# Expert weights travel in the scattered rows: weighting and finite tests move from the combines into the experts' stages

## The diff under test

- The row's two unused numbers now hold INVERSE (one over the sum of the chosen pair, or, in ffn1, probability times kept) and SECOND (the exponential of the second expert). The dispatch of rows waits for them as well. Two small instructions per turn of the two-expert gates are gone; in gnn0's last turn and in att3 the gates stand ahead of the places.
- In the experts' stages VectorE makes each row's share when it sets the targets. In ffn0 and ffn3 the copy out of the bank becomes a multiplication by the share, of the same size.
- In ffn1 the results take three steps: VectorE adds b2 (`biased_rows`), ScalarE weights (`weigh`), VectorE tests and replaces (`tests`, `replaced`), the last two for the quad two before. `set_targets`, which lets the next rows be loaded, stands in the third tile's place in place of the first's.
- The combines only add: no ScalarE work, one add of 128x512 for the second expert, no tests.
- A power of 128x64 on GpSimd moves from ffn0's combine to its experts' stage.

```diff
+TOKEN, FIRST, INVERSE, SECOND = range(D, ROW)
...
-            v.reciprocal(self.pair[:], self.pair[:]).then_inc(self.pair_inv, 1)
-            v.wait_ge(self.pair_inv, now)
-            v.tensor_scalar(r.gate[0][:, at], self.pair[:], 1.0, None, ALU.mult)
-            v.tensor_tensor(r.gate[1][:, at], self.second[:], self.pair[:], ALU.mult).then_inc(self.routed, 1)
+            v.reciprocal(row[:, :, INVERSE], self.pair[:]).then_inc(self.routed, 1)
...
         g.wait_ge(self.slots_ready, done)
+        g.wait_ge(self.routed, done)
         g.wait_ge(self.h_ready, done)
...
+                if name == "ffn0":
+                    g.tensor_scalar(c.norm[:], c.norm[:], 1e-6, None, ALU.add).then_inc(degrees_ready, 1)
+                    g.wait_ge(degrees_ready, 1)
+                    g.tensor_tensor(c.norm[:], c.norm[:], c.minus_half[:], ALU.pow)
                 every_turn(g, scatter, QUADS)
...
                     v.wait_ge(other_ready, now)
-                    v.scalar_tensor_tensor(other[:], other[:], float(TOKENS), rows_in[par][:, :, D], ALU.mult, ALU.add).then_inc(token_ready, 1)
+                    if m.top > 1:
+                        v.scalar_tensor_tensor(share[par][:], other[:], 0.5, rows_in[par][:, :, SECOND], ALU.is_lt, ALU.max).then_inc(larger, 1)
+                        v.wait_ge(larger, now)
+                        v.tensor_tensor(share[par][:], share[par][:], rows_in[par][:, :, INVERSE], ALU.mult)
+                    else:
+                        v.tensor_scalar(share[par][:], rows_in[par][:, :, INVERSE], 1.0, None, ALU.mult)
+                    v.scalar_tensor_tensor(token[:], other[:], float(TOKENS), rows_in[par][:, :, TOKEN], ALU.mult, ALU.add).then_inc(token_ready, 1)
...
-                    if m.gated:
-                        ins = v.tensor_copy(rows_out[par][:], y)
...
+                    v.tensor_tensor(rows_out[par][:], y, share[par][:, :, None].broadcast_to([P, Q, D]), ALU.mult).then_inc(y_ready, 1)
+
+                def biased_rows(q, par):
+
+                    experts = quad_experts(v, q)
+                    wait_past(v, y_ready, q)
+                    v.wait_ge(y_ps, (q + 1) * Q)
...
+                    for k in range(Q):
+                        ins = v.tensor_tensor(biased[:, k:k + 1, :], y[:, k:k + 1, :], b2[:, ds(experts[k], 1), :], ALU.add)
+                    ins.then_inc(biased_ready, 1)
+
+                def tests(q, par):
+
+                    wait_past(v, scattered[par], 8 * Q * (q - par))
+                    v.wait_ge(targets_set, q + 1)
+                    v.tensor_scalar(scatter_at[par][:], targets[:, ds(q * Q, Q)], 0.0, None, ALU.add)
+                    v.wait_ge(weighted, q + 1)
+                    v.tensor_scalar(lowest[:], biased[:], -FLT_MAX, -1e4, ALU.is_lt, ALU.mult)
+                    v.tensor_scalar(rows_out[par][:], biased[:], FLT_MAX, 1e4, ALU.is_gt, ALU.mult)
+                    v.tensor_scalar(finite[:], biased[:], 0.0, 0.0, ALU.mult, ALU.is_equal).then_inc(tested, 1)
+
+                def replaced(q, par):
+                    v.wait_ge(tested, q * 2 + 1)
+                    then(v, v.tensor_tensor(rows_out[par][:], rows_out[par][:], lowest[:], ALU.add), tested, q * 2 + 2)
+                    hold(v, c)
+                    v.copy_predicated(rows_out[par][:], finite[:].bitcast(I32), biased[:]).then_inc(y_ready, 1)
...
-                        if k == 0:
-                            set_targets(q, par)
-                        if k == 3 and not first:
-                            results(q - 1, 1 - par)
+                        if m.gated:
+                            if k == 0:
+                                set_targets(q, par)
+                            if k == 3 and not first:
+                                results(q - 1, 1 - par)
+                        else:
+                            two = not (isinstance(q, int) and q < 2)
+                            if k == 1 and two:
+                                tests(q - 2, par)
+                            if k == 2:
+                                set_targets(q, par)
+                            if k == 3:
+                                if two:
+                                    replaced(q - 2, par)
+                                if not first:
+                                    biased_rows(q - 1, 1 - par)
...
-                results(QUADS - 1, 1)
+                if m.gated:
+                    results(QUADS - 1, 1)
+                else:
+                    tests(QUADS - 2, 0)
+                    replaced(QUADS - 2, 0)
+                    biased_rows(QUADS - 1, 1)
+                    tests(QUADS - 1, 1)
+                    replaced(QUADS - 1, 1)
...
+                def weigh(q, par):
+                    a.wait_ge(biased_ready, q + 1)
+                    for k in range(Q):
+                        ins = a.activation(biased[:, k, :], biased[:, k, :], ACT.Copy, scale=share[par][:, k:k + 1])
+                    ins.then_inc(weighted, 1)
...
+                        if not m.gated and k == 0 and not (isinstance(q, int) and q < 2):
+                            weigh(q - 2, par)
...
-                        wait_past(pe, y_ready, q - 1)
+                        wait_past(pe, y_ready if m.gated else biased_ready, q - 1)
...
-                    v.wait_ge(weighted, t + 1)
+                    v.wait_ge(loaded[par], 16 * m.top * (t // DEEP + 1))
                     acc = y[par][0]
-                    if m.capacity:
...
-                        v.tensor_scalar(instead[:], acc[:], FLT_MAX, 1e4, ALU.is_gt, ALU.mult)
-                        v.tensor_scalar(lowest[:], acc[:], -FLT_MAX, -1e4, ALU.is_lt, ALU.mult)
-                        v.tensor_scalar(finite[:], acc[:], 0.0, 0.0, ALU.mult, ALU.is_equal).then_inc(nan_fix, 1)
...
-                        for k in range(TT):
-                            ins = v.scalar_tensor_tensor(acc[:, k, :], y[par][1][:, k, :], r.gate[1][:, ds(t * TT + k, 1)],
-                                                         acc[:, k, :], ALU.mult, ALU.add)
-                        then(v, ins, summed, t + 1)
+                    if m.top > 1:
+                        then(v, v.tensor_tensor(acc[:], acc[:], y[par][1][:], ALU.add), summed, t + 1)
                     then(v, v.tensor_tensor(c.X[:, rows_, :], c.X[:, rows_, :], acc[:], ALU.add), used, t + 1)
...
-                    for k in range(TT):
-                        ins = a.activation(y[par][0][:, k, :], y[par][0][:, k, :], ACT.Copy, scale=r.gate[0][:, ds(t * TT + k, 1)])
-                    ins.then_inc(weighted, 1)
```

More of the change, by code:

```diff
@@ L475, in turn @@
                     if not first:
-                        route.vector_gates(v, t - 1, before)
+                        route.vector_gates(v, t - 1, 1 - par, before)
                     if first:
@@ L494, in _ @@
                 route.vector_chosen(v, TURNS - 1, TURNS)
+                route.vector_gates(v, TURNS - 1, 1, TURNS)
                 route.vector_places(v, TURNS - 1, 1, TURNS)
-                route.vector_gates(v, TURNS - 1, TURNS)
             @block.scalar
@@ L549, in turn @@
                     if not first:
-                        route.scalar_exp(a, t - 1)
+                        route.scalar_exp(a, t - 1, 1 - par)
                     a.wait_ge(r_ps, t + 1)
@@ L558, in _ @@
                 route.scalar_hT(a, TURNS - 1)
-                route.scalar_exp(a, TURNS - 1)
+                route.scalar_exp(a, TURNS - 1, 1)
             @block.tensor
@@ L725, in sb @@
         return ctx.enter_context(nc.sbuf_tensor(f"{name}_{n}", shape, dt))
-    r.gate = [sb(f"gate{k}", [P, TILES]) for k in range(m.top)]
     r.used = sb("used", [P, m.count])
@@ L781, in __init__ @@
         self.chosen = sb("chosen", [P, TT, E], BF16)[:] if m.top > 1 else self.hot[:, 0, :, :]
-        self.key, self.second, self.second_no, self.den, self.pair = (sb(n, [P, TT]) for n in "key second second_no den pair".split())
+        self.key, self.second_no, self.den, self.pair = (sb(n, [P, TT]) for n in "key second_no den pair".split())
         self.by_expert = sb("by_expert", [P, E])
@@ L896, in vector_chosen, with vector_gates @@
         v.tensor_reduce(self.by_expert[:], self.chosen.rearrange("p k e -> p e k"), AX.X, ALU.add).then_inc(self.counted, 1)
-    def vector_gates(self, v, t, now):
-        m, r = self.m, self.r
-        at = ds(t * TT, TT)
+    def vector_gates(self, v, t, par, now):
+        m, row = self.m, self.h[par]
         v.wait_ge(self.exp_ready, now)
@@ L905, in vector_gates @@
         if m.top > 1:
-            v.tensor_scalar(self.pair[:], self.second[:], 1.0, None, ALU.add).then_inc(self.pair_sum, 1)
+            v.tensor_scalar(self.pair[:], row[:, :, SECOND], 1.0, None, ALU.add).then_inc(self.pair_sum, 1)
             v.wait_ge(self.pair_sum, now)
@@ L935, in vector_places @@
             v.wait_ge(self.pair_inv, now)
```

(84 more changed lines are left out.)

## The computation

```python
# ffn0: 16 experts, hidden 256, two per token (ffn3: 8 experts, hidden 341, same idea, 1e-9 in the sum)
probs = softmax(x @ gate_w + gate_b)
top_probs, top_idx = top_k(probs, 2)
top_probs = top_probs / sum(top_probs)
y = sum over the two experts of top_probs * ((silu(x @ w1[e]) * (x @ w2[e])) @ w3[e])

# ffn1: 8 experts, hidden 512, one per token, with a capacity
idx = argmax(probs); prb = probs[idx]
kept = pos < C                      # pos: the token's place in its expert's list
hmid = relu(buf @ w1[e] + b1[e])
ybuf = hmid @ w2[e] + b2[e]
y = ybuf[idx, pos] * (prb * kept)
y = nan_to_num(y, nan=0.0, posinf=10000.0, neginf=-10000.0)

x = x + y
```

## Where the time went without the edit

| what | value |
|---|---|
| median of three runs | 3140.63 us |
| the profiled execution's own time | 3142.59 us |
| its span | 3140.8 us |
| busy: TensorE, VectorE, ScalarE, GpSimd | 2546.1, 2240.0, 1730.4, 873.3 us |
| combine of ffn1, one test of 128x512 (three per turn, starts 0.34 us apart) | 0.42 us |
| combine of ffn1, sum of the two tests; predicated copy | 0.69; 0.73 us |
| a turn's four statistics (ffn0 and ffn1) | 0.87 us |
| combine of ffn0, four weighted adds, then the add to X | 1.12, then 0.69 us |
| ScalarE weighting a turn's four tiles | 1.28 us |
| experts of ffn1, from 1060 to 1170 us: scatters of results, VectorE idle in all | 54 (13.5 quads), 36.3 us |
| experts of ffn1, VectorE copies results from the bank, adding b2, per quad | 1.28 us |

### One profiled run, no edit

The page is one execution under the profiler, slowest core; times in us unless marked ns, Lnnn a source line. Parts: engine busy times, 40 slices in busy tenths (PEclk is TensorE's granted clock), DMA queues, the critical chain, the costliest instruction groups (busy, mean ns, idle before and its releaser), DMA issues. The chain is left out here.

```text
span 3140.8 us, 68405 instructions
## 1 busy us (share of the span) xinstructions
PE 2546.1 (81%) x19578; PEld 2064.2 (66%) x19578; DVE 2240.0 (71%) x6587; ACT 1730.4 (55%) x5002; POOL 873.3 (28%) x863
## 2 busy tenths in 40 slices
PE   5899995995476990669999999799996888759992
PEld 4677774995375890546777877466663555559992
DVE  5777774665776567568888886699995788745555
ACT  2344433664574552646566564577774787636664
POOL 0233333665154340500100011000001244534442
PEclk9899997998687995779999999899998999869996
DMA  5111112333421222400000000000001000012225
GB/s 200 47 58 60 53 47 62 86 85 107 156 73 59 56 61 60 160 20 1 1 0 0 0 1 1 30 28 20 20 20 63 11 27 26 30 52 63 61 62 180
DMA packets 142561, 168.73 MB, mean 54 GB/s; under 512 B 19920, under 2 KB 118224, under 8 KB 141776
## 3 DMA queue, kind: packets, MB, share of 16 engines
q1 hardware_dynamic: 116688, 118.67, 12.5%
q0 software_dynamic: 21504, 44.74, 4.2%
q10 hardware_dynamic: 4224, 3.59, 0.4%
HBM read 115.87 MB, written 51.05 MB: 53 GB/s over the span
## 5 line engine op out<-in xcount | busy, mean ns | idle before, releaser
L1220 POOL DMA_INDIRECT y_rows<-ffn_e_rows_out,ffn_e_scatter_at x352 | 339.8, 965 | 383.9 <-DVE ffn_e_rows_out L1248 216.6
L1362 PE MATMUL bank<-ffn_e_xT,ffn_e_mine 128*128 128x128 f32 x3360 | 439.1, 278 | 2.2 <-ACT ffn_e_xT L1294 1.4
L1362 PEld LDWEIGHTS bank<-ffn_e_xT,ffn_e_mine 128*128 128x128 f32 x3360 | 409.7, 195 | 3.4 <-ACT ffn_e_xT L1294 2.2
L744 POOL DMA_INDIRECT sorted_rows<-ffn_rows,ffn_slot x320 | 315.3, 985 | 280.8 <-issue 268.1
L1296 ACT ACTIVATE ffn_e_mine<-constants 128x512 f32 (+1 forms) x352 | 250.2, 712 | 113.1 <-issue 65.1
L1268 DVE TENSOR_TENSOR ffn_e_hid<-ffn_e_act,bank 128x256 f32<-128x256 f32 (+1 forms) x280 | 136.0, 486 | 222.6 <-ACT ffn_e_act L1322 181.3
L1372 PE MATMUL bank<-ffn_e_mine,ffn_e_hid 128*128 128x128 f32 x1968 | 278.0, 276 | 2.7 <-DVE ffn_e_hid L1272 2.4
L2701 ACT ACTIVATE gnn_prob<-bank,gnn_low 128x256 f32<-128x256 f32 x512 | 203.4, 500 | 107.3 <-DVE gnn_low L2615 107.3
L1372 PEld LDWEIGHTS bank<-ffn_e_mine,ffn_e_hid 128*128 128x128 f32 x1968 | 247.6, 192 | 5.5 <-DVE ffn_e_hid L1272 5.1
L1322 ACT ACTIVATE ffn_e_act<-bank 128x256 f32<-128x256 f32 (+1 forms) x280 | 120.9, 432 | 106.2 <-PE bank L1362 105.4
L2615 DVE TENSOR_REDUCE gnn_low<-bank 128x2 f32<-128x512 f32 x256 | 158.9, 682 | 24.1 <-PE bank L2800 21.3
(11 more groups left out here) (509 smaller groups left out, 6416.8 us busy)
## 6 DMA issues: line engine op xcount, KB each, us to landing
g_adj<-in_adjT SPq DMA_DIRECT2D x48, 512.0 KB, 3.9
ffn_e_rows_in<-sorted_rows SPq DMA_DIRECT2D x346, 66.0 KB
ffn_c_y<-y_rows SPq DMA_DIRECT2D x80, 256.0 KB, 3.0
g_adj_rows<-in_adj SPq DMA_DIRECT2D x16, 512.0 KB, 4.2
gnn_adj<-in_adjT SPq DMA_DIRECT2D x16, 512.0 KB, 3.9
constants<-in_ffn SPq DMA_DIRECT2D x1, 6281.0 KB, 22.3
y_rows<-ffn_e_rows_out,ffn_e_scatter_at POOLq DMA_INDIRECT x352, 2.2
constants<-in_ffn SPq DMA_DIRECT2D x1, 5204.0 KB, 16.3
```

The costliest lines, as they stand in the source:

```text
L744: eng.indirect_dma_start(c.sorted_rows, bass.IndirectOffsetOnAxis(r.slot[par][:, k, j:j + 1], 0), r.rows[par][:, j, :], None).then_inc(r.d ...
L1220: g.indirect_dma_start(c.y_rows, bass.IndirectOffsetOnAxis(scatter_at[par][:, k:k + 1], 0), rows_out[par][:, k, :], None).then_inc(scatter ...
L1362: ins = pe.matmul(chunk(part, ch), chunk(weights[:, i * HALF:(i + 1) * HALF], ch), x, start=True, stop=True)
```

## Forecast, written ahead of the run

VectorE was taken to bound ffn1's combine and, after the change, its experts in TensorE's place. Terms -42 - 8 - 3 + 16 + 7 + 2 = -28 us, -25 with late loads: 3115 us, between 3098 and 3132.

## Measured

About level: a run takes 0.44% more time than it did.

The kernel after the change takes 3156.15 us (median of 8 runs, 3150.84 to 3158.66) against 3141.82 us before in the same session. The ratio is 1.0044, 95% interval 1.0033 to 1.0055: slower by 14 us. The profiled execution has a span of 3156.3 us, at the same mean granted clock as before (0.91).

The account below looks back on a forecast made before the run.

Parts of the forecast that it names:

- three places counted at 2 us in all: Two routing stages forecast at 0, and the experts of ffn0, together with ffn3's, at +2 us.
- The gain of the combines: Combines lose weighting and tests: -42 us in ffn1, -8 us in ffn0, -3 us in ffn3.
- The late loads: ffn1's experts: later set_targets delays the next rows' loads, adding some TensorE wait; allowance moves -28 to -25 us.
- stalls of over 3 us per quad: ffn1's experts: late loads plus VectorE's chain stall TensorE, +55 us or more, kernel 3150 us; chance of slower 0.05.
- VectorE as the bound: ffn1's experts: tests fill VectorE's 2.7 us idle per quad; quad about 9.1 us, 16 quads pay 1 us each, +16.
- ScalarE "has room": ffn1's experts: ScalarE can take the weighting, 1.28 us more per quad, with no cost counted.
- The tail of ffn1's experts: After the last product in ffn1's experts, weighting and twice tests add 7 us.
- Routing counted as 0: Routing: gates lose two small instructions, GpSimd's dispatch gains a wait; 0 us.
- The experts of ffn0: Product replaces a same-size copy, small instructions added beside idle VectorE: +2 us for ffn0's and ffn3's experts together.

## Afterwards

### Why the prediction was wrong

**The main cause.** The forecast was 25 us faster and the kernel became 14 us slower. The change took 57 us out of the combines, where 53 us were forecast, but the experts' stage of ffn1 grew by 47.8 us where 23 us had been counted (and 3 us more for late loads), and three places counted at 2 us in all grew by 25 us. In ffn1's experts the quad of four tiles went from 8.20 to 10.62 us because of two limits that stand side by side. First, the instructions that give the row buffer back were moved from the first to the third tile's place, so that TensorE waits 2.4 us per quad for the next rows: in the kernel before, this move alone made the quad 10.28 us and the kernel 37 us slower. Second, the tests on VectorE, with the order they stand in, made the quad 10.33 us even with the rows released early. Set against the kernel before of the same session, releasing the rows early bought 6 us and leaving out the tests 8 us, but both together 39 us (3116 us, quad 8.38 us). With all tests kept, the rows released early and the biased results made ahead of the predicated copy in a second buffer, the kernel took 3128 us, 12 us less than before.

**The gain of the combines: right.** ffn1's combine was VectorE-bound and went from 69.4 to 25.2 us (-44.2, forecast -42), its turn from 4.18 to 1.50 us. ffn0's gave 8.2 us (forecast 8). ffn3's gave 4.2 us (forecast 3): its DMA share went from 0.87 to 1.00, so its loads and stores are what is left.

**The late loads: the step that failed first.** The prediction saw that the later set_targets, the instructions that give the row buffer back, delays the next loads. It gave this 3 us in the sum, and put stalls of over 3 us per quad at one chance in twenty. The order of time would have priced it. In a quad of the kernel after, read in order of time, TensorE was ready for the next rows 1.6 us after the release; the four loads take 1.9 us to issue and each 1.9 us (median) to land. So the transposes started 3.6 us after the release, and TensorE waited 2.4 us per quad, 33.7 us in 14. In 3 of 13 quads its granted clock then fell to 0.50 for a time, and those quads were 1.1 us longer than the others. The Trainium skill, in DMA: Bandwidth & Descriptors, section Anatomy of one DMA, gives each DMA a nearly constant cost of about 2.0 us, measured there for another issuing path; the median of 1.9 us here agrees in size. Its page Perfetto Trace Analysis, section Optimization Strategy, says that the same gap repeating on the engine that should be saturated can mean too few buffers for the next tile; here the gap repeated in all 14 quads, and releasing the two buffers earlier, without adding one, removed it.

**VectorE as the bound: right in sign, wrong in size and in reasoning.** The prediction filled VectorE's 2.7 us of idle time per quad with 2.7 us of tests, left an amount that it did not work out for the issue of instructions, and put the quad at 9.1 us: 1 us more in 16 quads, +16 us. Measured, from the start of the first quad's transposes to that of the last, the stage grew by 39.9 us. With the rows released early, the quad was 10.33 us though VectorE still waited 21.9 us in 13 quads for TensorE. What set it was a ring: ScalarE stood 2.5 us per quad at the weighting, which waits for VectorE's biased results behind the predicated copy; its copies of the next first weights came late, TensorE's product came late, and VectorE waited for it. With a second buffer, so that the biased results come ahead of that copy, the same work took 9.19 us per quad. That this is near the 9.1 us forecast is in part luck, since VectorE was busy for only 7.3 us of it. ScalarE "has room" was true of its busy time only.

**The tail of ffn1's experts: right.** The forecast was 7 us. From the start of the last quad's transposes to the last scatter of results the kernel before took 25.6 us and the kernel after 33.2 us, 7.6 us more. The stage's head, up to the first transposes, grew by 0.3 us.

**Routing counted as 0: wrong, by 19 us.** In gnn1 the dispatch on GpSimd waits for the finished gates, which for ffn1 come after the slots, and rstd of the next rows is made behind the dispatch; VectorE's wait for it grew from 14.5 to 25.8 us, and the stage by 12.1 us. Adding that wait to the kernel before lengthened the stage by 11.1 us. In att3 the gates stand ahead of the places and so ahead of the attention's normalisation, for which TensorE waits (4.6 us before, 10.8 us after); from gnn2 to att3 the change cost 6.8 us, and the order alone, put into the kernel before, 10.7 us. The prediction looked at how many instructions went, and not at what stands behind them in an engine's program.

**The experts of ffn0: +6.5 us, not 2.** The quad rose by 0.19 us, and TensorE's wait for rows in this stage from 17.3 to 22.7 us: the two small instructions now ahead of the release would delay the loads there too. This was read from the traces and not tried alone. The power that moved to this stage's head is not the reason: GpSimd ended it at 528.6 us, and the first results for it to scatter came at 539.9 us. In ffn3 the stage took 317.9 us before and 317.8 us after.

### What to carry to other kernels

When work moves between stages, follow what each moved instruction releases: a buffer given back two tiles later made the quad about as long as all the added work did. Lay the release, the issue and the landing along the time at which the next user comes, and do the same for each instruction that now stands behind a new wait in an in-order program. And where undoing one suspect brings little, undo both: two limits of nearly equal length hide each other, and busy times that leave room do not show either.

### What was not expected of the hardware

Four loads of 66 KB issued by one queue took 1.89 us to issue, as long as a load takes to land (1.9 us), so the issue was about half of the 3.6 us from the release to the transposes. With VectorE's busy time cut from 7.8 to 6.0 us per quad while the rows still came late, the quad changed by only 0.26 us. And in each of the three kernels with the late release, 3 of 13 quads had a granted clock of about 0.85, each with a stretch near 0.50 at the end of or right behind a wait of 2.0 to 2.7 us for rows, while in the kernel before and in the three with the early release all 13 had about 1.00. So a wait can cost more than its own length. Not every wait did: quads at a full clock stood behind waits of 2.0 us and more as well.
